# A four-layer graph network on one core: layer 0's self product fed from a host-turned x, with y left in PSUM and the layer norm statistics on other engines

### What does this kernel compute?

```python
def _layernorm(x, axis=-1, eps=1e-05):
    m = jnp.mean(x, axis=axis, keepdims=True)
    v = jnp.var(x, axis=axis, keepdims=True)
    return (x - m) / jnp.sqrt(v + eps)
...
    msg = h[dst] @ W_neigh.T + b_neigh
    neigh = jax.ops.segment_sum(msg, src, num_segments=n)
    deg = jnp.maximum(jax.ops.segment_sum(jnp.ones(src.shape, h.dtype), src, num_segments=n), 1.0)
    neigh = neigh / deg[:, None]
    out = jax.nn.relu(h @ W_self.T + b_self + neigh)
    x = h + out
    mean = jnp.mean(x, axis=-1, keepdims=True)
    var = jnp.mean(jnp.square(x - mean), axis=-1, keepdims=True)
    return (x - mean) * jax.lax.rsqrt(var + LN_EPS) * ln_gamma + ln_beta
...
x = _layernorm(x + _L0_gnn_ref(x, edge_index, ...), axis=-1)   # layer 0
x = _layernorm(x + _L1_gnn_ref(x, edge_index, ...), axis=-1)   # layer 1: relu(x W + b + agg W'), two norms nested
x = _layernorm(x + _L2_gnn_ref(x, edge_weight, ...), axis=-1)  # layer 2: edges only
x = _layernorm(x + _L3_gnn_ref(x, batch0, edge_index, ...), axis=-1)  # layer 3: attention over edges
```

### Which lines change?

The host hands in a second copy of x, `x_turned`, cut in tiles of 128 nodes and turned in each. In layer 0's node part that copy is loaded beside x; TensorE no longer turns x there; ScalarE makes the high part from it and GpSimd the low part. The product stays in one of four PSUM banks, and preact, residual, center and the inner squares all work in that bank until `outer` has read it. The squares take the sum in place of the negated mean (scaled by -D, and the root's factor divided by D cubed), so they wait for no mean; the inner mean and both shifts are on VectorE; the lags are shorter, and the index copy is apart from the gather. `mean` is dropped in the other parts.

```diff
@@ -612,14 +611,15 @@
                 return stats[:, t.slot, k:k + w]
-            def mean(eng, t):
-                eng.wait_ge(y_ready.sem, y_ready.upto(t))
-                eng.tensor_tensor(column(t, NEG_MEAN), column(t, SUM), mean_factor[:], ALU.mult)\
+            def mean(dve, t):
+                dve.wait_ge(y_ready.sem, y_ready.upto(t))
+                nc.vector.tensor_scalar(column(t, NEG_MEAN), column(t, SUM), -1.0 / D, None, ALU.mult)\
                     .then_inc(norm.mean.sem, 1)
             def squares(act, t):
-                act.wait_ge(norm.mean.sem, norm.mean.upto(t))
-                nc.scalar.activation(junk[:, t.half, :], y[:, t.slot, :], ACT.Square, bias=column(t, NEG_MEAN),
...
+                act.wait_ge(y_ready.sem, y_ready.upto(t))
+                nc.scalar.activation(junk[:, t.half, :], y(t), ACT.Square, bias=column(t, SUM), scale=-float(D),
                                      accum_out=column(t, SQUARES)).then_inc(norm.squares.sem, 1)
@@ -627,26 +627,22 @@
                     last = nc.scalar.activation(column(t, STD + k), column(t, SQUARES), ACT.Sqrt,
-                                                bias=var_term[:, k:k + 1], scale=factor / D)
+                                                bias=var_term[:, k:k + 1], scale=factor / float(D) ** 3)
                 last.then_inc(norm.std.sem, 1)
...
                 nc.vector.reciprocal(column(t, RSTD, width), column(t, STD, width)).then_inc(norm.rstd.sem, 1)
-            def shift(eng, t):
-                eng.wait_ge(norm.rstd.sem, norm.rstd.upto(t))
-                if width == 1:
-                    shifted = eng.tensor_tensor(column(t, SHIFT), column(t, RSTD), column(t, NEG_MEAN), ALU.mult)
-                else:
-                    shifted = eng.tensor_scalar(column(t, SHIFT, width), column(t, RSTD, width), column(t, NEG_MEAN),
-                                                None, ALU.mult)
-                shifted.then_inc(norm.scale.sem, 1)
+            def shift(dve, t):
+                dve.wait_ge(norm.rstd.sem, norm.rstd.upto(t))
+                nc.vector.tensor_scalar(column(t, SHIFT, width), column(t, RSTD, width), column(t, SUM), -1.0 / D,
+                                        ALU.mult, ALU.mult).then_inc(norm.scale.sem, 1)
             def apply(act, t):
...
                 target_free(act, t)
-                nc.scalar.activation(target(t), y[:, t.slot, :], ACT.Identity, bias=column(t, SHIFT),
+                nc.scalar.activation(target(t), y(t), ACT.Identity, bias=column(t, SHIFT),
                                      scale=column(t, RSTD)).then_inc(norm.applied.sem, 1)
@@ -868,7 +865,7 @@
                                        (7, norm("rstd", dve)), (5, residual), (7, norm("shift", dve)),
-                                       (2, low), (5, norm("mean", dve)), (1, run_sums),
+                                       (2, low), (1, run_sums),
                                        (7, weights.early(weights.low_chunk, dve))])
@@ -929,20 +926,24 @@
             cur = sb(f"cur_n{layer}", [P, UNROLL], I32, ph)
+            if inner:
+                xt = sb("xt", [P, UNROLL, DC, P], F32, ph)
             hi = sb(f"x_hi{layer}", [P, 2, DC, P], F32R, ph)
             lo = sb(f"x_lo{layer}", [P, 2, DC, P], F32R, ph)
-            y = sb(f"y{layer}", [P, UNROLL, D], F32, ph)
+            if not inner:
+                y = sb(f"y{layer}", [P, UNROLL, D], F32, ph)
             done = [sb(f"done{layer}{k}", [P, UNROLL, D], F32, ph) for k in range(len(y_drams))]
...
             gamma_beta = sb(f"gamma_beta{layer}", [P, 2, D], F32, ph)
-            turned_bank = [pb(f"pt_n{layer}{k}", [P, DC, P], F32, ph) for k in range(2)]
-            product_bank = [pb(f"pp_n{layer}{k}", [P, D], F32, ph) for k in range(2)]
             if inner:
+                product_bank = [pb(f"pp_n{layer}{k}", [P, D], F32, ph) for k in range(UNROLL)]
                 xb = sb("xb", [P, UNROLL, D], F32, ph)
...
                 stats2 = sb("stats_outer", [P, UNROLL, STATS], F32, ph)
-                centered = sb("centered", [P, 2, D], F32, ph)
+            else:
+                turned_bank = [pb(f"pt_n{layer}{k}", [P, DC, P], F32, ph) for k in range(2)]
+                product_bank = [pb(f"pp_n{layer}{k}", [P, D], F32, ph) for k in range(2)]
             weights = WeightSplit(ph, jobs)
@@ -952,13 +953,23 @@
             if inner:
-                norm1 = norm_steps(norm_inner, y, y_done, stats, junk, None, None)
-                norm2 = norm_steps(norm_outer, y2, y2_done, stats2, junk, lambda t: done[0][:, t.slot, :], done_free)
+                norm1 = norm_steps(norm_inner, lambda t: product_bank[t.slot][:], y_done, stats, junk, None, None)
+                norm2 = norm_steps(norm_outer, lambda t: y2[:, t.slot, :], y2_done, stats2, junk,
+                                   lambda t: done[0][:, t.slot, :], done_free)
             else:
-                norm1 = norm_steps(norm_outer, y, y_done, stats, junk, lambda t: done[0][:, t.slot, :], done_free,
+                norm1 = norm_steps(norm_outer, lambda t: y[:, t.slot, :], y_done, stats, junk,
+                                   lambda t: done[0][:, t.slot, :], done_free,
                                    width=3)
+            def bank(t):
+                return product_bank[t.slot if inner else t.half][:]
...
             def load(sp, t):
+                if inner:
+                    if t.has(UNROLL):
+                        sp.wait_ge(node_low_done.sem, node_low_done.upto(t, UNROLL))
+                    sp.dma_start(xt[:, t.slot], x_turned[bass.ds(t.times(1), 1), :, :, :]
+                                 .rearrange("o p c n -> p (o c) n")).then_inc(xt_landed.sem(t), 16)
                 if t.has(UNROLL):
@@ -991,7 +1002,7 @@
                         weights.load(sp)
-                in_steps(sp, NT, [(0, load_next), (3, load_weights), (11 if inner else 7, store)])
+                in_steps(sp, NT, [(0, load_next), (3, load_weights), (7, store)])
                 for ring in stores:
@@ -1002,11 +1013,13 @@
                 pool.wait_ge(fill_stored.sem, fill_stored.all(1))
-                def fetch(t):
+                def pick(t):
                     if t.has(UNROLL):
...
                     pick_index(pool, t, node_index_picked, cur, node_idx)
...
+                def fetch(t):
                     index_ready(pool, t, node_index_picked)
@@ -1027,23 +1040,32 @@
                                             ALU.mult, ALU.add).then_inc(applied_twice.sem, 1)
+                def low(t):
+                    pool.wait_ge(node_high_done.sem, node_high_done.upto(t))
+                    if t.has(2):
+                        pool.wait_ge(node_product_done.sem, node_product_done.upto(t, 2))
+                    nc.gpsimd.tensor_tensor(lo[:, t.half], xt[:, t.slot], hi[:, t.half].bitcast(F32),
+                                            ALU.subtract).then_inc(node_low_done.sem, 1)
...
                 if inner:
-                    in_steps(pool, NT, [(0, fetch), (2, add_beta), (3, norm1("mean", pool)),
-                                        (6, norm2("mean", pool)), (8, norm2("shift", pool))])
+                    in_steps(pool, NT, [(0, pick), (0, low), (1, fetch), (2, add_beta)])
                 else:
-                    in_steps(pool, NT, [(0, fetch), (5, apply_twice)])
+                    in_steps(pool, NT, [(0, pick), (0, fetch), (5, apply_twice)])
             def scalar(act):
                 def high(t):
-                    act.wait_ge(node_turned.sem, node_turned.upto(t))
+                    if inner:
+                        act.wait_ge(xt_landed.sem(t), xt_landed.landed(t))
+                    else:
+                        act.wait_ge(node_turned.sem, node_turned.upto(t))
                     if t.has(2):
                         act.wait_ge(node_product_done.sem, node_product_done.upto(t, 2))
-                    nc.scalar.activation(hi[:, t.half], turned_bank[t.half][:], ACT.Copy)\
+                    nc.scalar.activation(hi[:, t.half], xt[:, t.slot] if inner else turned_bank[t.half][:], ACT.Copy)\
                         .then_inc(node_high_done.sem, 1)
                 if inner:
-                    stages = [(9, norm2("apply", act)), (0, high), (4, norm1("squares", act)),
-                              (7, norm2("squares", act)), (4, norm1("std", act)), (7, norm2("std", act))]
+                    stages = [(0, high), (4, norm2("apply", act)), (1, norm1("squares", act)), (2, norm2("squares", act)),
+                              (1, norm1("std", act)), (2, norm2("std", act))]
                 else:
@@ -1070,32 +1092,26 @@
                     dve.wait_ge(node_gathered.sem(t), node_gathered.landed(t))
-                    nc.vector.tensor_tensor(product_bank[t.half][:], product_bank[t.half][:], g[:, t.slot, :],
-                                            ALU.add).then_inc(preact_done.sem, 1)
```

(83 more changed lines are left out.)

### Where does the old version spend its time?

The page is one execution under the profiler, slowest core; times in us unless marked ns, Lnnn a source line. Parts: engine busy times, 40 slices in busy tenths (PEclk is TensorE's granted clock), DMA queues, the critical chain, the costliest instruction groups (busy, mean ns, idle before and its releaser), DMA issues. The chain is left out here.

```text
span 1772.1 us, 30537 instructions
## 1 busy us (share of the span) xinstructions
PE 1464.6 (83%) x6654; PEld 1109.9 (63%) x6654; DVE 1317.9 (74%) x3397; ACT 895.8 (51%) x2091; POOL 969.1 (55%) x1440
## 2 busy tenths in 40 slices
PE   2759997878787659999999949994999999299993
PEld 1348875555555448878788837663788887266661
DVE  8969868878788858867777748884455555979994
ACT  2312126666666631138788857774333333246664
POOL 2743328888888733325555547885433330047775
PEclk9769999999999969999999979997999999599996
DMA  2046544555555445449999965564687774023332
GB/s 107 2 149 198 164 135 141 168 170 167 171 170 171 139 166 183 163 157 321 316 314 327 309 244 169 181 186 155 219 248 238 246 240 143 0 67 110 108 115 79
DMA packets 143605, 312.54 MB, mean 176 GB/s; under 512 B 20145, under 2 KB 25305, under 8 KB 143301
## 3 DMA queue, kind: packets, MB, share of 16 engines
q1 hardware_dynamic: 100836, 181.02, 30.2%
q0 software_dynamic: 42720, 130.99, 24.6%
HBM read 192.88 MB, written 123.98 MB: 179 GB/s over the span
## 5 line engine op out<-in xcount | busy, mean ns | idle before, releaser
L692 PE MATMUL pp_n<-w_hi,x_hi 128*128 128x512 f32 x632 | 263.1, 416 | 42.6 <-DVE y L1087 39.1
L692 PE MATMUL pp_n<-w_hi,x_lo 128*128 128x512 f32 x632 | 249.5, 395 | 0.0
L692 PE MATMUL pp_n<-w_lo,x_hi 128*128 128x512 f32 x632 | 249.4, 395 | 0.0
L666 POOL DMA_INDIRECT g<-neigh_rows,cur_n x158 | 157.5, 997 | 130.0 <-POOL cur_n L657 125.6
L692 PE MATMUL pp_e<-w_hi,edge_hi 128*128 128x512 f32 x480 | 201.9, 421 | 7.9 <-DVE y L858 7.5
L692 PE MATMUL pp_e<-w_hi,edge_lo 128*128 128x512 f32 x480 | 191.2, 398 | 0.0
L692 PE MATMUL pp_e<-w_lo,edge_hi 128*128 128x512 f32 x480 | 191.2, 398 | 0.0
L796 ACT ACTIVATE edge_hi<-sums 128x512 fp32r<-128x512 f32 x120 | 75.3, 628 | 225.1 <-DVE sums L829 224.9
L829 DVE TENSOR_TENSOR_SCAN sums<-same_run,sums,pt_e 128x128 f32<-128x128 f32 (+1 forms) x468 | 185.5, 457 | 1.9 <-PE pt_e L888 0.2
L692 PEld LDWEIGHTS pp_n<-w_hi,x_hi 128*128 128x128 f32 x632 | 118.7, 188 | 80.2 <-DVE x_lo L1066 40.5
L1066 DVE TENSOR_TENSOR x_lo<-pt_n,x_hi 128x512 fp32r<-128x512 f32 x158 | 108.6, 688 | 66.6 <-ACT x_hi L1041 66.6
(11 more groups left out here) (208 smaller groups left out, 4130.8 us busy)
## 6 DMA issues: line engine op xcount, KB each, us to landing
values<-done SPq DMA_DIRECT2D x234, 256.0 KB, 4.2
neigh_rows<-rows SPq DMA_DIRECT2D x80, 256.0 KB, 2.0
x<-in_x SPq DMA_DIRECT2D x78, 256.0 KB, 2.9
x<-values SPq DMA_DIRECT2D x78, 256.0 KB, 4.1
pair<-values SPq DMA_DIRECT2D x39, 512.0 KB, 5.1
out_x<-pair SPq DMA_DIRECT2D x39, 512.0 KB, 3.9
w_stage<-in_L_gnn_W SPq DMA_DIRECT2D x3, 1024.0 KB, 5.5
node_row<-sorted_src_row SPq DMA_DIRECT2D x40, 64.5 KB, 3.1
```

Source lines behind the costliest of these rows:

```text
L666: nc.gpsimd.indirect_dma_start(to[:, t.slot, :], None, x_dram, bass.IndirectOffsetOnAxis(ap=cur[:, t.slot:t.slot + 1], axis=0))\
L692: last = nc.tensor.matmul(bank, a[:, c, :], w[slot][:, c, w_cols], start=(c == 0 and a is hi and w is w_hi), stop=(c == DC - 1 and a is lo))
```

### How fast was the old version?

| What | Value |
|---|---|
| Time, median of 3 (lowest to highest) | 1775.0 us (1774.66 to 1776.42) |
| Span of the profiled execution | 1772.1 us |
| Busy share PE / DVE / ACT / POOL | 83% / 74% / 51% / 55% |
| Layer 0, node part: first y_outer to last output scaling | 268.5 to 626.9 us |
| Steady tile there: 65 tiles of x plus beta in 300 us | 4.6 us a tile |
| One tile's product there, 12 matmuls | 450.06 to 453.10 us |
| DVE a tile: low 0.69, preact 0.69, residual 0.67, center 1.13, outer 0.74 us | 242 of 300 us busy |
| ACT a tile: high 0.58, squares 2 x (0.71 + 0.19), roots 2 x 0.28, apply 0.82 us | 199 of 300 us busy |
| POOL a tile: x plus beta 1.28, gather 1.00, means 0.65 and 0.70, shift and index 0.18 each | 246 of 300 us busy |
| Layer 1, node part (640 to 1000 us) | PE 354 of 360 us busy |

### Faster or slower?

Slower: a run takes 22.6% more time than it did.

| | Before | After |
|---|---|---|
| Median (lowest to highest), 4 runs each | 1775.71 us (1774.66 to 1778.23) | 2177.85 us (2175.65 to 2179.53) |
| Ratio after to before, 95% interval | | 1.2264 [1.2247, 1.2282] |
| Span of the profiled execution | 1772.1 us | 2175.4 us |

The account below looks back on a forecast made before the run. The prediction took a ring of engines waiting for each other through the product, two tiles a turn, to bound layer 0's node part. It summed 1775 - 11 - 8 + 4 - 2 = 1758 us, range 1734 to 1784.

Parts of the forecast that it names:

- none of them sets the pace; the new ring does: Layer 0's node part: DVE about 3.3 us, POOL 3.7, 12 matmuls 3.0 a tile; engines waiting in a ring limit instead.
- the ring that was added up: Layer 0's node part, preact through outer squares, high, low and product to preact two tiles later: 8.95 us, 4.47 a tile.
- The clock: Strongest way to end slower: longer ring, idle PE at times granted lower clock; 4.85 us a tile, 1787 us; slower 0.20.
- The single costs: Layer 0's node part: POOL's low costs 1.28 us; center, read from PSUM, falls from 1.13 to about 0.7 us.
- The ends: Layer 0's node part: its start costs about 4 us, its end needs about 8 us less.
- The start: Layer 0's node part: low(0) stands behind GpSimd's wait for the stored edge rows, costing about 4 us.
- The tail: End of layer 0's node part: four steps instead of up to nine need about 8 us less.
- Everything behind layer 0: Means dropped elsewhere bring 1 or 2 us; layer 1's node part is bound by PE and stays.
- the steady tiles: Layer 0's node part: 4.47 us a tile against 4.62, over 79 tiles 11 us gained.

### Why was the prediction wrong?

The forecast was 1758 us, from 1734 to 1784; measured were 2177.85 us.

**The main cause.** In the change's list for GpSimd the gather of a tile stands behind the low part of the next tile, and GpSimd runs its list in order. The low part waits for ScalarE's high part, that stands behind the outer squares, these wait for VectorE's outer sum, and that is behind preact; preact waits for the gather. So each tile's gather starts only when the tile before it is almost through, and its 3.7 us from issue to use lie open in every tile: 9.98 us from preact to preact, where the kernel before needed 4.6. Shown by runs: with only the gather put ahead of the low part the kernel took 1837.23 us, 341 of the 402 us back, and preact's waits for the gather (203.5 us in 300) were gone. (That run put it ahead in the list and cut its lag from 1 to 0; which of the two would have been enough was not run.) With the gather left and 8 of the 12 matmuls taken out it took 2178.13 us, no change. With the outer squares taken out of that ring by a later lag it took 2113.43 us, 64 us less, where the length of ScalarE's wait in the ring gave 61.

**The step that failed: "none of them sets the pace; the new ring does".** The kind of limit was right: engines waiting in a ring, none of them full. But the ring that was added up ran through the product, two tiles a turn. The diff has two ways from the low part back to preact, the product and the gather. The one through the gather closes after one tile, because its lag is 1 and its place is behind the low part, so its length counts in full for each tile while the other's is halved. The old list had the gather first and at lag 0, and in the old trace nothing waited for it but a single time; its price was therefore read as zero. The split of the index copy from the gather, which takes away a wait of 0.81 us on an engine that had time to spare, was what put the gather there.

**The ring that was added up** was somewhat short, and it was not the only one left. In the run with only the gather moved ahead, a preact at 450.71 us leads to the low part at 455.58, the product at 456.98 and the preact two tiles on at 460.07: 9.36 us where 8.95 were forecast. From preact to the outer squares it took 3.08 us instead of 2.8, because the inner mean now stands ahead of outer on VectorE (0.27 us); the handovers to GpSimd and to PE cost about 0.1 us each; the squares took 0.72 us instead of 0.9. That is 4.68 us a tile against 4.62 of before: by this ring alone the steady part would have gained nothing. Yet that kernel took 5.40 us a tile. Outer also waits for x plus beta, which stands behind the low part in GpSimd's list, so outer sum, outer squares, high part, low part and x plus beta close a ring of one tile, 5.31 us; 33 of 55 outer sums waited for it (50.4 us in 300), and the product two tiles on started 10.9 us later on average behind a fast product as behind a slow one. The prediction left out this way too. The run with the gather ahead and the outer squares a lag later, 1801.94 us, is 35 us below that with the gather alone; it shortens both rings and does not tell them apart.

**The clock** was named as a way to end slower, at 1787 us, and appeared much stronger, yet as a consequence and not the cause in the changed kernel: the granted clock was 0.67 there, with PE idle 4.1 to 5.6 us before each product, and cutting its work did not change the time. Once the gather is out of the way the product is on the path and the clock does cost. With gather and x plus beta both ahead of the low part, PE was idle about 3.5 us before each pair of products, the clock was 0.80, two tiles took 10.9 us instead of 9.36, and the kernel 1849.47 us. Its turns with 7 or 8 slow matmuls (0.43 us behind the one before instead of 0.23) took 10.7 to 11.1 us, those with 13 or 14 took 11.9; from these, as an estimate, a slow matmul costs 0.15 us of the turn, and eight of them 1.2 us. With the outer squares moved as well, gaps of 1.4 us and the clock 0.99, the kernel took 1770.58 us. Of the 79 us between, the shorter ring accounts for 30; the other 49 go with even spacing and the higher clock. The same shows within one execution of the kernel with the gather ahead and the squares late: 5.1 us a tile while the products went in pairs at 0.84, 4.45 us when they were evenly spaced at 0.99. How spacing and clock act on each other is not shown: with only the gather ahead the gap behind a slow product was the shorter one (0.6 to 1.0 us, against 2.2 to 2.8 behind a fast one). The Trainium skill, TensorE: Matmul & The Clock Gate, section "HAM oscillation — how this bites in real kernels", describes waits between bursts of matmuls that bring the clock back down; the traces agree (0.67 with gaps above 4 us, 0.84 with 2.5 to 2.8 us before each pair, 0.99 with gaps of 1.4 us). It describes the waits as those for a DMA; in these runs PE itself waits for GpSimd's low part.

**The single costs** were right. The low part on GpSimd took 1.26 us (1.28 forecast), and center, reading PSUM in place of SBUF, fell from 1.13 to 0.75 us (0.7 forecast). Its spread before, 0.73 to 2.06 us, became 0.75 to 0.76. The Trainium skill, SBUF — State Buffer, section "SBUF: two separate sides", says that a VectorE operation with two SBUF inputs and a GpSimd operation that reads SBUF take a shared port as an exclusive lock; the fall and the vanished spread agree with that, though no run isolated it, and outer, which also read two SBUF tensors before, took an even 0.74 to 0.75 us in the same loop.

**The ends** were about right too. The start cost 5.6 us more (4 forecast): the first low part had to wait for the stored edge rows until 253.7 us, and the first product behind it ran mostly at the lower clock (254.96 to 260.5 us). The tail got 6.3 us shorter (8 forecast). Everything behind layer 0 gained 6.0 us (2 forecast, from the dropped means); in the six other kernels, whose program is the same there, the gain was 1.4 to 6.5 us, and no run ties it to the means. Together -7 where -6 were forecast. The whole miss lies in the steady tiles, +410 us where -11 were forecast.

What stays open: why the products go in pairs with gather and x plus beta ahead of the low part (3.1 to 3.6 us before each pair), and up to about 560 us with the gather ahead and the outer squares late (2.5 to 2.8 us), and what ends it there. With only the gather ahead, where x plus beta holds the outer sums apart, they did not pair. Taking x plus beta out of that one-tile ring by its place in the list brought nothing: 1849.47 us against 1837.23.

### What carries over to other kernels?

When a change alters lags or the order of stages in a software pipeline, write down each way by which a stage comes back to itself through the engines' lists, with the number of tiles that it passes in one turn, and divide its length by that number; an asynchronous gather counts with its whole time to landing. A gather belongs ahead of everything in its queue that waits for another engine, above all ahead of work for a later tile. Taking work off busy engines gives nothing where a ring sets the pace, and evenly spaced products are worth keeping for the clock: 1.4 us between them kept it at 0.99, 2.5 to 2.8 us before each pair left it at 0.84, 3.5 us at 0.80.

### What did the runs show of the hardware that was not expected?

- With the destination in PSUM the accumulator read behind an operation on VectorE took 0.14 us (142 ns mean), with the destination in SBUF 0.08 us (84 ns); before the change the same residual stage, writing SBUF, showed 82 ns.
- At half the clock a 128x512 matmul starts 0.43 us after the one before it, against 0.23. Changes between the two levels fall in the middle of a product, not only between products: in the kernel with the low part last the step went from 0.23 to 0.43 us within a product that had begun at full speed after 3.28 us of idleness.
- A gather whose index copy stands right before it waits 0.81 us for it on GpSimd in nearly every tile; with the low part between them the wait was 0.2 us at most.
